# Products that nobody reads, put into TensorE's waits in two routings and ahead of a graph layer, and bias transposes moved by three tiles

**Profile.** One profiled execution on the slowest core, in us unless ns is written; L12 is line 12 of the kernel. 1 busy time (PEld: TensorE's weight loads), 2 busy tenths in 40 slices (PEclk: granted clock), 3 DMA queues, 4 the chain that ended last, 5 costly groups with the idle time before them and its releaser, 6 DMA issues.

```text
span 1125.4 us, 29842 instructions
## 1 busy us (share of the span) xinstructions
PE 998.3 (89%) x11862; PEld 771.8 (69%) x11863; DVE 646.8 (57%) x1318; ACT 393.0 (35%) x649; POOL 108.5 (10%) x154
## 2 busy tenths in 40 slices
PE   5799887697989999998999999999999679945994
PEld 2244445677878998887998888899888534532441
DVE  6998677998895258488622222225812366664342
ACT  1343234576673146458411111114612512120111
POOL 2000000120000000000000000000000130101442
PEclk9899987799989999998999999999999779978998
DMA  4341153299986047378800000004342248155442
GB/s 137 132 158 38 38 209 112 73 369 357 326 323 234 19 168 279 131 270 324 292 19 9 19 19 19 9 19 168 120 188 85 56 128 267 48 197 118 124 131 66
DMA packets 62674, 163.00 MB, mean 145 GB/s; under 512 B 5793, under 2 KB 14433, under 8 KB 62561
## 3 DMA queue, kind: packets, MB, share of 16 engines
q1 hardware_dynamic: 52480, 133.45, 33.2%
q0 software_dynamic: 7280, 23.87, 6.8%
q10 hardware_dynamic: 2880, 5.24, 1.2%
HBM read 143.15 MB, written 20.71 MB: 146 GB/s over the span
## 4 chain that ended last, share of the span: by engine, by line
PE 59%; DVE 10%; issue 5%; ACT 4%; DMA 3%; ACTq 1%; DVEq 1%; POOL 0%; POOLq 0%; SPq 0%
PE PS L1413 46%; PE PS L1498 4%; DVE U L443 4%; PE PS L1602 3%; PE PS L1541 2%; ACT U L439 2%; PE PS L1623 2%; DMA R<-xn_tokens,U 1%; DMA base_rows<-U 1%; ACT R L1822 1%; PE PS L1406 1%; PE PS L1492 1%; DVE R L909 1%; ACT R L1750 1%; PE PS L1597 0%
## 5 line engine op out<-in xcount | busy, mean ns | idle before, releaser
L1413 PE MATMUL PS<-R,U 128*128 128x128 f16 x9600 | 554.0, 221 | 22.2 <-DVE R L880 18.6
L1413 PEld LDWEIGHTS PS<-R,U 128*128 128x128 f16 x9600 | 549.9, 99 | 28.4 <-DVE R L880 19.7
L443 DVE SCALAR_TENSOR_TENSOR U<-U 128x1024 f16<-128x1024 f32 x192 | 222.3, 1219 | 48.3 <-ACT U L439 46.7
L439 ACT ACTIVATE U<-U 128x1024 f16<-128x1024 f32 x192 | 186.5, 1049 | 76.0 <-issue 68.2
L1413 PE MATMUL PS<-U,R 128*128 128x512 f16 x480 | 107.0, 379 | 0.0
L880 DVE SCALAR_TENSOR_TENSOR R<-PS,R 128x512 f16<-128x512 f32 x20 | 13.8, 689 | 133.8 <-ACT R L1728 133.8
L1750 ACT ACTIVATE R<-PS,R 128x128 f32<-128x128 f32 x160 | 44.6, 370 | 131.2 <-PE PS L1413 131.2
L1321 PE MATMUL PS<-U,R 128*128 x312 | 76.5, 406 | 13.5 <-DVE U L840 12.2
L1413 PEld LDWEIGHTS PS<-U,R 128*128 128x128 f16 x480 | 46.1, 98 | 52.2 <-DVE R L901 0.5
L840 DVE TENSOR_SCALAR U<-R 128x1024 f16 x156 | 74.3, 476 | 0.2
L1321 PEld LDWEIGHTS PS<-U,R 128*128 x312 | 32.1, 103 | 57.6 <-issue 27.7
(11 more groups left out here) (323 smaller groups left out, 789.5 us busy)
## 6 DMA issues: line engine op xcount, KB each, us to landing
U<-in_L_ffn_wv_dram SPq DMA_DIRECT2D x32, 1024.0 KB, 7.5
U<-in_L_ffn_w_dram SPq DMA_DIRECT2D x30, 1024.0 KB, 5.4
U<-in_L_ffn_wg_dram SPq DMA_DIRECT2D x28, 1024.0 KB, 6.9
U<-in_L_ffn_W_dram SPq DMA_DIRECT2D x24, 512.0 KB, 9.3
slots_y<-R ACTq DMA_DIRECT2D x20, 256.0 KB, 2.6
edge_counts<-R SPq DMA_DIRECT2D x16, 256.0 KB, 2.0
U<-in_L_ffn_wg_dram SPq DMA_DIRECT2D x2, 2048.0 KB, 15.3
U<-edge_counts SPq DMA_DIRECT2D x1, 4096.0 KB, 14.0
```

What stands on the lines that cost most here:

```text
L439: nc.scalar.activation(half(block, 0, range(PIECE)), piece, ACT.Copy, scale=W_UP).then_inc(hi_done, 1)
L443: nc.vector.scalar_tensor_tensor(half(block, 1, range(PIECE)), piece, W_UP, half(block, 0, range(PIECE)), ALU.mult, ALU.subtract).then_inc ...
L1413: last = nc.tensor.matmul(out, left(a), right(b), start=(start and n == 0 and a + b == 0), stop=(stop and n == len(pairs) - 1 and a == 1))
```

**Timings so far.**

| what | value |
|---|---|
| time, median of 3 | 1124.27 us (1123.99 to 1124.55) |
| profiled execution: its time, its span | 1127.19 us, 1125.4 us |
| mean granted TensorE clock | 0.942 |
| busy PE, DVE, ACT, POOL | 89%, 57%, 35%, 10% |
| chain that ended last | PE 59%, DVE 10%, issue 5%, ACT 4%, DMA 3% |
| of it, base rows stored | DMA base_rows<-U 1% |

**Computes.**

```python
x = x + _L0_gnn_ref(_layernorm(x), edge_index, W, b)          # D^-1/2 (A+I) D^-1/2 (x W^T + b)
x = x + _L0_ffn_ref(_layernorm(x)[None], router, w1, wg, wv, w2, ...)[0]
#   softmax over 8 experts, the best two per token; per expert
#   h = x w1 + b1;  y = (silu(h wg + bg) * (h wv + bv)) w2 + b2;  out = sum of gate * y
x = x + _L1_gnn_ref(_layernorm(x), wc, wn, bias, edge_index)  # x wc + mean over neighbours of x wn + bias
x = x + _L1_ffn_ref(_layernorm(x)[None], Wr, br, W1, W2, W3)[0]
#   the best two of 8 logits; expert = the larger index of the two; gelu((x W2) * (x W1)) W3
```

**Change tried.** A helper on TensorE makes n products of 128x128 by 128x512 (bf16, all ones) into a bank of PSUM that is free at that moment; nothing reads them. It is called at thirteen places: four from the last logits of the first routing up to the first token transposes, one behind those and one ahead of the first expert slot, two ahead of the second graph layer and one behind its first transposes, and four in the second routing, on either side of its rank products and of the first transposes of its slots. The bias transposes of the experts move from tile 2 to tile 5 of the first graph layer, and ScalarE's copies of them from its tile 3 to its tile 6.

```diff
+                def stay_busy(bank, n):
+
+                    for _ in range(n):
+                        nc.tensor.matmul(PS[:, bank, :], ones_b[:, :], ones_b[:, 0:1].broadcast_to([P, HALF]), start=True, stop=True)
+
...
                     neighbours(i)
-                    if i == 2:
+                    if i == 5:
                         pe.wait_ge(cb_made, NT)
                         pe.wait_ge(bias_in, 48)
...
                 logits(NT - 3)
+                stay_busy(5, 4)
                 token_transposes(NT - 1)
                 logits(NT - 2)
                 logits(NT - 1).then_inc(r0.logits_ps, 1)
+                stay_busy(3, 20)
                 positions(pe, r0)
+                stay_busy(3, 6)
                 pe.wait_ge(first_hots, 1)
...
                 last.then_inc(first_ps, 1)
+                stay_busy(3, 18)
...
                 x_transposes()
+                stay_busy(3, 4)
                 hidden(0)
...
                 pe.wait_ge(r0.dest_ready, 1)
+                stay_busy(6, 6)
...
+                stay_busy(4, 28)
                 pe.wait_ge(cb_seen, 1)
                 nc.tensor.transpose(PS[0:1, 5, P:2 * P], any_row, ident[:, :]).then_inc(cb_ps, 1)
                 pe.wait_ge(lo_done, split_before + 2 * DK)
+                stay_busy(4, 14)
...
                     transposes(i, mid, XN, i % 2)
                     if i == 0:
+                        stay_busy(4, 4)
                         features(0)
...
                 last.then_inc(r1.pairs_ps, 1)
+                stay_busy(3, 6)
                 positions(pe, r1)
+                stay_busy(3, 20)
...
                 pe.wait_ge(r1.dest_ready, 1)
                 first = pe.value_load(expert_of[0:1, 0:1], min_val=0, max_val=E - 1)
                 rest = pe.value_load(rtab1[0:1, 0:1], min_val=T // P - 2, max_val=SLOTS1 - 2)
+                stay_busy(3, 20)
                 pe.wait_ge(x1_in, 16)
                 x1_transposes()
+                stay_busy(3, 3)
                 pe.wait_ge(mix1_in, 48 * E)
...
-                    if i == 3:
+                    if i == 6:
                         act.wait_ge(bias_ps, 1)
```

**Outcome.** About level: a run takes 0.37% less time than it did.

The kernel with the change took 1118.28 us (median of 11, 1116.29 to 1122.77) and the kernel before, in the runs beside it, 1122.16 us (median of 11, 1119.92 to 1125.52). The ratio is 0.9963, 95% interval 0.9951 to 0.9975, which is 2.8 to 5.5 us. The change makes the kernel faster by 0.37%.

The account below looks back on a forecast made before the run. TensorE was taken to lead only in stretches, elsewhere waiting for VectorE or a DMA, its clock then falling to 0.50. Terms: -7.3 - 2 + 2.7 = -6.6 us, so 1117.7 us, range 1112.5 to 1122.

Parts of the forecast that it names:

- The first stage: First graph layer and first routing, up to the experts: 7.3 us gained in sum, handed on by the experts.
- the bias move: First graph layer, tile 2: the 3.3 us wait for bias rows and 1.7 us of slow products go, 5.0 us.
- 1.5 at the last 16 logits: First routing: four fillers ahead of the last transposes let the last 16 logits take about 1.9 us instead of 3.42.
- 0.8 at the small products and the first token transposes: First routing, with twenty fillers in the wait of 5.11 us: these run at full clock, about 0.8 us gained.
- The second graph layer: Fillers of 28 and 14 products around its start: net 2 us gained, called unsure.
- 2.6 us gained at the first 12 products: Second graph layer: the 12 products that take 5.27 us would cost about 2.7 us.
- an overrun of 1 to 2.5: Second graph layer: the 14 fillers, up to 6 us when slow, overrun the 3.7 us before the first transposes.
- The last 20 fillers: Second routing: they take 4.4 us or more, so first transposes and the base rows' stores come about 2.7 us late.

**Why the time came out near the forecast, and where its steps missed.**

The time forecast was 1117.7 us, and 1118.28 was measured. The times agree better than the gains: the forecast gain was 6.6 us, and the measured one is 4.1 (2.8 to 5.5). The forecast started from 1124.27 us, the median of the first three runs of the kernel before, and the median of all eleven is 1122.16. That difference of 2.1 us hides most of the miss, and it is luck. The sign and the place of the main gain were right, and the gain was put too high.

The main cause of the outcome is the move of the bias transposes, and not the fillers. With the move alone the kernel took 0.9961 of the time before (0.9950 to 0.9973), the same as with the whole change (0.9963, 0.9951 to 0.9975). With the thirteen filler blocks alone it took 0.9992 (0.9976 to 1.0008). In tile 2 of the first graph layer TensorE had waited 3.30 us for bias rows that a DMA was still bringing, and the 16 products behind that wait took 5.30 us instead of 3.62, at a granted clock of 0.69 (157 to 160 us). Three tiles later the rows are there. The fillers gain at two places, and their last block pays it back. Of the forecast 6.6 us, 5.0 were the move, timed at 4.4; the other 1.6 were the fillers, timed at 0.9 alone and at nothing that shows on top of the move.

**The first stage was forecast at -7.3 us, 5.0 of them from the bias move.** The move was right: from the end of the first 48 aggregation products to the gate products of the first expert slot, the kernel before took 62.2 us, and with the move alone 57.5, so 4.7 us, and the timed difference was 4.4 (0.39% of 1122.9). TensorE was the limit there, as the argument had it, and the experts handed the shift on.

The fillers of the first routing were to add 2.3 us: 1.5 at the last 16 logits, and 0.8 at the small products and the first token transposes behind them. The same stretch shows 1.7 to 2.5 us for them (57.5 us without, 55.1 to 55.8 with), nearly all from ahead of the first long wait. Up to the end of the logits it took 29.2 us in each of the three profiles with the move and the wide blocks, and 31.1 in the two with the move and no blocks: 1.9 us, and only the block of 4 stands in that part. The five blocks behind it, 54 products, changed the rest from 26.5 us to 25.9, 26.1 and 26.6. The last is the change itself: there the clock fell inside the block of 20, which took 6.18 us, against 4.51 in three other profiles, with a wait of 5.11 us to fill. So the 0.8 was a term put too high. Without these six blocks the kernel was slower than the change by 0.07% only, with intervals that overlap; the times don't confirm this part.

**The second graph layer was forecast at -2 us, and the traces show -3.4.** The forecast's own terms don't give 2: 2.6 us gained at the first 12 products, less an overrun of 1 to 2.5, leaves 0.1 to 1.6. Both of them were there. The block of 14 overran by 1.2 us, the transposes and the wait behind it took 2.0 us instead of 2.5, and the first 12 products took 2.76 instead of 5.27, in sum 1.8 us. What the forecast left out is tile 1, about 1.7 us more. In the kernel before, TensorE waited 2.30 us ahead of the transposes of tile 2, and right behind them, in the first products of tile 1, the clock fell a second time (1.00 from 918 to 919 us, 0.64 to 920, 0.50 to 922). They took 4.44 us:

```profile
917.95 0.63 PE L1492 MATMUL PS<-ident,R 128*128 128x128 f32 x4 [2.30 <-DVE R L1066]
918.41 4.44 PE L1498 MATMUL PS<-U 128*128 128x512 f16 x12
```

With the fillers and the same wait of 2.30 us they took 2.75 in three of four profiles. In the fourth, from the same instructions here, the clock did fall, and the stage gained 1.3 us and not 3.4. By time the three blocks were worth about 2.1 us (ratio 0.9982 without them, 0.9963 with), from intervals that overlap a little.

The Trainium skill, "TensorE: Matmul & The Clock Gate", Part 1 (the HAM clock gate), says that the window over which the activity monitor behind the clock looks is free-running and isn't reset when a kernel starts, so that how many matmuls run slowly varies from run to run. By that, a filler block's gain is a spread and not a number. The eight profiles agree in the variation: the first 48 aggregation products, alike in all and ahead of every change, took from 12.06 to 13.23 us.

**The last 20 fillers were forecast at +2.7 us.** The mechanism was right in each link, and the net size came near by two misses that offset each other. The fillers' operands have nothing to do with the tokens, so they start as soon as the plan (which slot takes which tokens) is there, about 3 us after the lists, at a clock that has fallen again (0.55 from 1003 to 1006 us), and take 6.14 us where the forecast had 4.4 or more. The tokens land before they end. The first token transposes came 9.66 us after the lists instead of 5.84, so 3.8 us late and not 2.7, and VectorE's copy, the stores of the base rows and their DMA of 9.50 us follow on the chain. Faster products behind, for which the forecast had no term, give back about 0.9 us on average (from the tokens to the end 105.5 to 107.2 us with the block, mean 106.2, and 106.6 to 107.9 without, mean 107.1, leaving out the kernel before, whose stores took 11.81 us). That leaves 2.9. By time, the change without this one block took 0.9934 of the time before (0.9914 to 0.9954), and with it 0.9963: 3.3 us. The two blocks ahead of the lists, 6 and 20 products, gained nothing: the stretch that they stand in took 9.6 us in all eight profiles, with them and without.

**What stays open.** The stages sum to -4.7 - 2.0 - 3.4 + 2.9 = -7.2 us, and the times show 4.1. The bias move's part agrees with its own timed run. The gap is in the fillers: their stages sum to -2.5 us, and timed they are worth 0.9 alone (the interval reaches 2.7) and next to nothing on top of the move. Each stage's figure rests on one to four profiles, and the kernel before on one, whose execution took 1127.19 us against a median of 1122.16. The experts' stage, which isn't in the sum, took from 683.9 to 686.2 us in the eight profiles, a spread as large as a filler term, and its cause wasn't looked for. That the fillers' gain is smaller in most executions than in those profiled fits this, but wasn't shown.

**Clock or instruction.** At the second graph layer and at the last block it is shown that the fillers gain by the clock and lose by their own time. With each of the 153 filler products cut from 512 columns to one, at the same places, the second graph layer took 99.53 us, as in the kernel before, and the whole kernel 0.9956 of the time before (0.9943 to 0.9970), which is the bias move's figure. In the first routing the test is less clean. With the narrow products the last 16 logits took 2.37 us, between the 3.42 without any and the 1.97 with the wide ones; the granted clock was 0.93 there, against 0.69 with none. So the gain goes with the clock there too, but one profile doesn't show what held it.

The Trainium skill, "TensorE: Matmul & The Clock Gate", Part 1, "Wait — 56ns, not 53.3ns?", gives 426.7 ns from one 512-column matmul to the next at 1.2 GHz and 215.7 ns at 2.4 GHz. The traces agree: from the start of the first 12 products of the second graph layer to the start of the next 12 it took 5.09 us in the kernel before, 424 ns each, with the granted clock at 0.50 up to 911 us (907.35 to 912.44), and 2.60 us after the change, 217 ns each, with the clock at 1.00 (900.82 to 903.42).

**What to carry to other kernels.**

Look first for the wait itself: a product moved behind the DMA that it had waited for gave, with two lines, all that thirteen blocks of idle work and the move gave together. A filler in a wait is worth what the products behind it gain: in the traces the four ahead of the last logits gained 1.9 us, the 54 in the five blocks behind them at most 0.6, and 26 ahead of the second routing's lists nothing. It costs in full what it runs past the wait, so size it for the low clock (20 took 6.2 us, not 4.4) and keep it away from an instruction that a transfer on the chain depends on. Judge it by times over many runs: one pair of profiles showed 8.9 us where the medians showed 4.

**What the runs showed of the hardware.**

Filler products at the start of a long wait didn't keep the clock up to its end. After the block of 28 had ended, 5.64 us of idle time followed in the profile after the change, and the granted clock read 0.66 from 890 to 892 us and 0.50 from 892 to 896; the next 14 then ran at it.

```profile
888.00:890.00 2.00, 0.30 (x2) 0.00 (x0) 0.00 (x0) 1.97 (x4) 1.48 (x2) 1.00 0.30 63
890.00:892.00 2.00, 0.00 (x0) 0.00 (x0) 0.00 (x0) 1.94 (x4) 1.61 (x2) 0.66 0.66 209
892.00:894.00 2.00, 0.05 (x1) 0.05 (x2) 0.27 (x2) 1.60 (x4) 1.39 (x3) 0.50 0.75 209
894.00:896.00 2.00, 2.00 (x6) 0.79 (x7) 1.93 (x3) 0.00 (x0) 1.70 (x2) 0.50 0.67 203
```

The clock can also fall while TensorE is busy. In the profile after the change TensorE was busy in each microsecond from 182 to 188, with the last logits and then the block of 20, and the granted clock read 1.00 up to 184 us, 0.54 to 185 and 0.50 to 187; in three other profiles it stayed at 1.00 through that block. The block itself (4.51 us there) took 6.18.

And one program's clock isn't the same from run to run. In the eleven runs of the change the mean granted clock read 0.959 to 0.968, and the longest run (1122.77 us) had the lowest. The same three blocks at the second graph layer gained 3.2 to 3.4 us in three profiles and 1.3 in a fourth.
